# Small constants in two transfers, column sums two pairs later, and a new order of the mask steps at the end of start-up

### What does this kernel compute?

```python
def _L0_attn_ref(data, weight, mask):
    block_mask = mask.reshape(nb, 32, kb, 32).astype(jnp.float32).sum(axis=(1, 3)) > 0
    elem_mask = jnp.repeat(jnp.repeat(block_mask, 32, axis=0), 32, axis=1)
    return jnp.einsum('bsk,nk->bsn', data, weight * elem_mask)

def _L0_ffn_ref(x, W_base, b_base, lora_A, lora_B, router_W, router_b, domain_prior, active):
    y = jnp.einsum('bth,oh->bto', x, W_base) + b_base
    z = jnp.einsum('bth,erh->bter', x, lora_A[active])
    contribs = jnp.einsum('bter,eor->bteo', z, lora_B[active]) * SCALING
    logits = (jnp.einsum('bth,eh->bte', x, router_W) + router_b)[..., active]
    alpha = jax.nn.softmax(jnp.log(domain_prior[active] + EPS) + logits / GAMMA, axis=-1)
    return y + jnp.einsum('bteo,bte->bto', contribs, alpha)

# x (2, 8192, 4096), both weights 4096 x 4096
xn = _layernorm(x, axis=-1)
s = _L0_attn_ref(xn, weight, mask)
g = _silu(_L0_ffn_ref(xn, ...))
return x + s * g
```

### What does the change do?

The bias, the identity and the other small constant matrices come in one transfer of 128x328 words; it is issued after the first piece of base tile 0 has landed. The five expert indices ride with the other selection constants, so that there are two transfers and not four; a second copy of the identity is gone. In the start-up, the column sums of the first three base tiles are formed behind pairs 2, 6, 10 and 14 and not behind 0, 4, 8 and 12. In the last token tile, `bcast_rstd` and `zw_rows` stand one pair later, and the LoRA start stands two chunks of tile 1 later. On VectorE the two last reductions of mask 0 follow pairs 6 and 8 and not 3 and 5, `texp_evac(0)` follows pair 11 and not 13, and the first reduction of mask 1 stands ahead of `fin_stat(3)`.

```diff
-    cf = E(nc.sbuf_tensor("cf_sb", [128, 72], F32))
-    cb = E(nc.sbuf_tensor("cb_sb", [128, 640], BF16))
+    cst = E(nc.sbuf_tensor("cst_sb", [128, 328], F32))
+    cf = cst[:, 0:72]
+    cb = cst[:, 72:328].bitcast(BF16)
-    acti = E(nc.sbuf_tensor("acti", [128, 5], I32))
-    quart = cb[:, 512:640]
+    quart = ident_b
-    selc = gbuf[:, 0:54]
+    selc = gbuf[:, 0:59]
+    acti = gbuf[:, 54:59].bitcast(I32)
...
             y_pair(0, j)
-            if j % 4 == 0:
-                if j == 0:
-                    eng.wait_ge(init_c, 32)
+            if j % 4 == 2:
+                if j == 2:
+                    eng.wait_ge(init_c, 16)
                 for i in range(NI):
-                    tile_sum(pb[6][:, i:i + 1], y_tile(i), 2 * j, 2 * j + 8, opens=i == 0)
+                    tile_sum(pb[6][:, i:i + 1], y_tile(i), 2 * j - 4, 2 * j + 4, opens=i == 0)
...
             if j == 8:
                 bcast_mean(2)
-            if j == 10:
+            if j == 11:
                 bcast_rstd(2)
-            if j == 13:
+            if j == 14:
                 zw_rows(2)
-        y_chunks(1, 0, 4)
+        y_chunks(1, 0, 6)
         lora_start(2)
         lora(3, 2, False).then_inc(y_cl, 1)
-        y_chunks(1, 4, 12)
+        y_chunks(1, 6, 12)
         mask_sum(0)
...
                 if t == 3 and j == 13:
-                    texp_evac(0)
                     wm_mult(0, 0)
                 if t == 3 and j == 14:
                     wm_mult(0, 1)
                 if t < 3 and j in (9, 10, 11, 13):
                     y_evac(3 if j == 13 else j - 9, t - 1)
+                if t == 3 and j == 11:
+                    texp_evac(0)
                 if t == 3 and 11 <= j <= 13:
                     y_evac(j - 11, 2)
                 if t == 2 and j in (12, 14):
                     mask_red(0, j // 2 - 6)
-                if t == 3 and j in (3, 5):
-                    mask_red(0, (j + 1) // 2)
+                if t == 3 and j in (6, 8):
+                    mask_red(0, j // 2 - 1)
         y_evac(3, 2)
         wm_mult(0, 2)
         wm_mult(0, 3)
+        mask_red(1, 0)
         fin_stat(3)
...
-        for q in range(4):
+        for q in range(1, 4):
             mask_red(1, q)
...
         wm_mult(1, 1)
+        wm_mult(1, 2)
         s_evac(0, 2)
-        wm_mult(1, 2)
         wm_mult(1, 3)
...
         eng.dma_start(out=selc, in_=d_sel).then_inc(init_s, 16)
-        eng.dma_start(out=acti[:], in_=d_act).then_inc(init_s, 16)
-        eng.dma_start(out=cb[:], in_=d_cb).then_inc(init_c, 16)
-        eng.dma_start(out=cf[:], in_=d_cf).then_inc(init_c, 16)
         eng.wait_ge(sel_d, 9)
         eng.activation(lnp, prs2, AF.Ln).then_inc(lnp_d, 1)
+        cast_done(eng, "wb", 0, 0)
+        eng.dma_start(out=cst[:], in_=d_cst).then_inc(init_c, 16)
         for j in range(NP):
             square(0, j)
```

More of the change, by code:

```diff
@@ L141, in build_program @@
     d_rp = nc.dram_tensor("rp", [128, 512], F32, kind="ExternalInput").ap()
[L142 to L145, removed]
+    d_cst = nc.dram_tensor("cst", [128, 328], F32, kind="ExternalInput").ap()
+    d_sel = nc.dram_tensor("selc", [128, 59], F32, kind="ExternalInput").ap()
     d_out = nc.dram_tensor("out", [NN, NT, 128, TB], F32, kind="ExternalOutput").ap()
@@ L963, in vector_program @@
         eng.memset(lzv[:, :, 36:37], 1.0).then_inc(zero_d, 1)
-        eng.wait_ge(init_s, 32)
-        eng.tensor_copy(actf, acti[:]).then_inc(sel_d, 1)
+        eng.wait_ge(init_s, 16)
+        eng.tensor_copy(actf, acti).then_inc(sel_d, 1)
         eng.wait_ge(sel_d, 1)
@@ L1381 @@
     cf[:, 40:72] = bbase.reshape(NN, 128).T
-    cb = np.zeros((128, 640), BF)
+    cb = np.zeros((128, 512), BF)
     cb[:, 0:128] = np.eye(128)
@@ L1386 @@
     cb[:, 384 + 37] = 1
-    cb[:, 512:640] = rows[:, None] == rows[None, :]
-    selc = np.zeros((128, 54), np.float32)
+    selc = np.zeros((128, 59), np.float32)
     selc[:, 1:17] = np.arange(16)
@@ L1393 @@
     selc[:, 53] = (rows % 8) * 4 + rows // 32
+    selc[:, 54:59] = np.concatenate(
+        [np.broadcast_to(active.reshape(1, 4), (128, 4)), active[rows % 32 // 8][:, None]],
+        axis=1).view(np.float32)
     common = dict(
@@ L1400 @@
             rW.T.reshape(NK, 128, 16).transpose(1, 0, 2).reshape(128, 512)),
-        cf=cf, cb=cb, selc=selc,
-        actv=np.ascontiguousarray(np.concatenate(
-            [np.broadcast_to(active.reshape(1, 4), (128, 4)), active[rows % 32 // 8][:, None]],
-            axis=1)),
+        cst=np.concatenate([cf, cb.view(np.float32)], axis=1), selc=selc,
     )
```

### Where does the old version spend its time?

One profiled execution on the slowest core, in us unless ns is written; L12 is line 12 of the kernel. 1 busy time (PEld: TensorE's weight loads), 2 busy tenths in 40 slices (PEclk: granted clock), 3 DMA queues, 4 the chain that ended last, 5 costly groups with the idle time before them and its releaser, 6 DMA issues.

```text
span 1880.9 us, 27333 instructions; the slowest of 8 cores (1872.5 to 1880.9 us)
## 1 busy us (share of the span) xinstructions
PE 1827.9 (97%) x8812; PEld 830.9 (44%) x8988; DVE 1253.2 (67%) x2033; ACT 278.9 (15%) x321; POOL 390.2 (21%) x344
## 2 busy tenths in 40 slices
PE   4898999999999999999999999999999999999999
PEld 2343444444444444444444444444444444444444
DVE  3466565676676667676667677667667666767664
ACT  2444100111111111111111110111111111111110
POOL 3331321122121121111212111212112212211221
PEclk8999999999999999999999999999999999999999
DMA  9994585554455544455554455555445554445550
GB/s 144 149 176 115 157 253 190 153 145 131 152 160 158 162 148 134 137 168 158 160 154 128 141 157 168 157 151 147 135 147 161 158 161 148 134 138 168 157 157 34
DMA packets 103100, 284.61 MB, mean 151 GB/s; under 512 B 11824, under 2 KB 12208, under 8 KB 102960
## 3 DMA queue, kind: packets, MB, share of 16 engines
q1 hardware_dynamic: 53136, 193.22, 35.3%
q10 hardware_dynamic: 37584, 67.36, 11.1%
q0 software_dynamic: 12240, 22.29, 8.0%
HBM read 271.55 MB, written 33.55 MB: 162 GB/s over the span
## 4 chain that ended last, share of the span: by engine, by line
PE 92%; DMA 3%; issue 2%; DVE 2%; POOL 1%; ACT 0%; DVEq 0%; ACTq 0%; POOLq 0%
PE pb L516 44%; PE pb L537 41%; PE pb L408 2%; DMA xn<-xa 2%; DMA wbuf<-wbp 1%; PE pb L428 1%; PE pb L439 1%; PE pb L474 1%; PE pb L417 1%; PE pb L528 0%; POOL xres L1270 0%; DVE pooled L769 0%; DVE gbuf L919 0%; ACT gbuf L1189 0%; PE pb L453 0%
## 5 line engine op out<-in xcount | busy, mean ns | idle before, releaser
L516 PE MATMUL pb<-xn,wbuf 128*128 128x512 bf16 x3980 | 879.7, 379 | 5.4 <-DVE wbuf L797 0.8
L537 PE MATMUL pb<-xn,wbuf 128*128 128x512 bf16 x3509 | 776.3, 379 | 4.2 <-issue 0.5
L516 PEld LDWEIGHTS pb<-xn,wbuf 128*128 128x128 bf16 x4064 | 394.6, 98 | 472.8 <-issue 2.6
L537 PEld LDWEIGHTS pb<-xn,wbuf 128*128 128x128 bf16 x3584 | 346.1, 98 | 416.2 <-issue 6.3
L1270 POOL TENSOR_TENSOR xres<-xres,gbuf 128x512 f32<-128x512 f32 x127 | 190.3, 1498 | 730.0 <-DVE gbuf L937 724.4
L719 DVE TENSOR_TENSOR sb<-wbuf 128x512 f32<-128x512 bf16 x224 | 211.7, 945 | 157.2 <-ACT wbuf L1166 117.6
L1264 POOL TENSOR_TENSOR gbuf<-gbuf,rbc 128x512 f32<-128x512 f32 x128 | 151.8, 1187 | 653.9 <-ACT gbuf L1189 653.8
L1189 ACT ACTIVATE gbuf<-gbuf,cf_sb 128x512 f32<-128x512 f32 x128 | 92.0, 721 | 853.1 <-DVE gbuf L923 845.9
L1166 ACT CAST wbuf<-stage 128x1024 bf16<-128x1024 f32 x112 | 116.3, 1041 | 594.4 <-issue 518.4
L797 DVE TENSOR_TENSOR wbuf<-stage,texp 128x1024 bf16<-128x1024 f32 x128 | 158.2, 1239 | 2.6 <-DMA stage<-wp 1.6
L722 DVE TENSOR_TENSOR sb<-sb 128x256 f32<-128x256 f32 x224 | 141.7, 633 | 24.0 <-DVE sb L719 0.9
(11 more groups left out here) (118 smaller groups left out, 447.0 us busy)
## 6 DMA issues: line engine op xcount, KB each, us to landing
stage<-mkp SPq DMA_DIRECT2D x128, 512.0 KB, 4.7
stage<-wp SPq DMA_DIRECT2D x128, 512.0 KB, 4.6
stage<-wbp SPq DMA_DIRECT2D x112, 512.0 KB, 4.6
xres<-xa ACTq DMA_DIRECT2D x128, 256.0 KB, 3.2
out<-xres ACTq DMA_DIRECT2D x127, 256.0 KB, 2.5
xn<-xa POOLq DMA_DIRECT2D x64, 256.0 KB, 9.6
wbuf<-wbp POOLq DMA_DIRECT2D x12, 256.0 KB, 11.5
stage<-wbp POOLq DMA_DIRECT2D x4, 256.0 KB, 10.1
```

The costliest lines, as they stand in the source:

```text
L516: mm = eng.matmul(bank("s", i, t)[:], w[:, kc * 128:(kc + 1) * 128], xq(t, kc), start=kc == 0, stop=kc == NK - 1)
L537: mm = eng.matmul(bank("y", i, t)[:], w[:, kc * 128:(kc + 1) * 128], xq(t, kc), start=False, stop=kc == NK - 1)
```

### How fast was the old version?

| | before |
|---|---|
| median of 3 runs | 1883.07 us |
| all runs | 1882.32, 1883.07, 2261.28 us |
| profiled execution | 1882.47 us, span 1880.9 us |
| spans of the 8 cores | 1872.5 to 1880.9 us |
| TensorE busy | 1827.9 us (97%) |
| VectorE busy | 1253.2 us (67%) |
| ScalarE, GpSimd busy | 278.9 us (15%), 390.2 us (21%) |
| TensorE waits, 0 to 80 us | 15.0 us for x, 14.7 us for base weights |
| granted TensorE clock, 30 to 45 us | 0.73 |
| granted TensorE clock, 180 to 210 us | 0.93 |

### What was predicted before the run?

TensorE was taken to bound almost all of the kernel. Terms 5.8 + 1.2 + 0.7 = 7.7 us off 1883.07 gave 1875.4 us; with about a microsecond taken off the gain, 1876.5 us, range 1872 to 1882.

### What happened to the run time?

The edit hardly moved the run time (-0.49%).

| | before | after |
|---|---|---|
| median of 5 runs | 1882.32 us | 1873.33 us |
| profiled execution | 1882.47 us | 1871.8 us |
| its span, slowest core | 1880.9 us | 1870.4 us |
| TensorE busy | 1827.9 us (97%) | 1823.8 us (98%) |
| VectorE busy | 1253.2 us (67%) | 1252.4 us (67%) |

The ratio after to before is 0.9951, with a 95% interval of 0.9937 to 0.9965: the kernel became 9.2 us faster, give or take 2.6 us. The highest time of before (2261.28 us) and the highest of after (1949.05 us) come from disturbed runs, which the ratio leaves out.

What follows compares the result with a forecast made beforehand.

Steps and rivals of the forecast that it cites:

- The wait of 5.85 us: TensorE's wait for texp before the last token tile's statistics; texp ready at about 173.4 us, so 5.8 us gained whole.
- The clock: Eight matmuls starting at 182.00 us take 3.10 us, elsewhere 1.90 us; without the idle stretch ahead, 1.2 us comes back.
- The start: First 80 us, waits for x and base weights: fewer small-constant packets and first pieces let past, 0.7 us by estimate.
- The early mask reduction: On VectorE: its 1.2 us fits into the 7.29 us idle before the statistics copy at 196.78 us, eating up no gain.
- A microsecond was taken off for small new waits: Allowance on the whole kernel: about a microsecond added to 1875.4 us, giving 1876.5 us.
- nothing behind 200 us was said to move: After 250 us TensorE waits at most 0.5 us in total and the change touches nothing there; only the first 200 us can move.

### Why was the prediction right, and which sizes were off?

The prediction said 1876.5 us, with 1872 to 1882 us as its range; the kernel takes 1873.33 us. The main cause is the one it named: the place of one VectorE instruction. VectorE forms texp, the 0-or-1 mask of weight tile 0, and TensorE may not overwrite the mask sum with its statistics before that. VectorE runs its list in order, and two pairs of square additions and two evacuations of base tiles stood in front of texp, none of which TensorE needed then. With this one instruction moved ahead of them, and nothing else changed, the kernel took 1874.29 us where before took 1882.51 us beside it; with it moved back in the changed kernel, 1880.25 us.

Point by point:

- The wait of 5.85 us, taken whole. The prediction had texp ready before TensorE asks for it and counted the whole wait as gained. It fell to 0.58 us. The claim held where texp alone was moved (0.87 us early), but not in the changed kernel. There two mask reductions of 1.21 us each had been put later on VectorE, nearer to texp, and TensorE came to the place sooner because its waits for the copy of the broadcast mean (1.2 us) and for the scaled rows (0.3 us) were gone. No run separates the two. From the mask sum to the first statistics matmul it is 5.1 us in the changed kernel and 4.5 us with texp alone.
- The clock, put at 1.2 us. This is the term that was mis-sized: it measured 1.95 us as a mean over the cores and 2.05 us on core 0. The group of eight matmuls with 3.10 us where others take 1.90 us was counted, but the eight statistics matmuls just ahead of them also ran at the lower clock, 1.92 us where they take 1.05 us at full clock. 1.20 + 0.87 = 2.07 us. With the wait filled by 24 throwaway matmuls the same 2 us came back, though texp was as late as ever: the granted clock stayed at 1.00, and the kernel took 1880.26 us against 1882.47 us of before beside it (ratio 0.9978 to 0.9998). The page "TensorE: Matmul & The Clock Gate" of the Trainium skill, section "Why this matters for your kernels", advises against long idle gaps of TensorE between bursts of matmuls, since the clock then falls to half; this case's trace agrees, with a granted clock of 0.55 behind 5.85 us of idling.
- The start, put at 0.7 us. With the constants and column sums changed alone the kernel took 1881.47 us against 1882.51 us, ratio 0.9986 to 1.0006. The last product of the three base tiles together ended at a mean of 139.8 us over the cores with these alone, and at 140.3 us both before and in the changed kernel, and the mean span of the cores did not move (1877.1 us with and without them). The term lies within the interval but isn't shown; on the average core the start brought nothing that can be measured.
- The early mask reduction, said to fit into VectorE's idle time of 7.29 us ahead of the statistics copy. In the changed kernel that idle time is gone, as TensorE is sooner at the squares sum that the copy needs. The reduction runs straight into it, and VectorE copies 1.5 us behind the start of that sum where it copied 0.7 us behind it. TensorE had other matmuls to do and its trace shows no wait there. So the reduction cost nothing that shows, but not for the reason given. VectorE in the changed kernel:

```profile
185.93 1.21 DVE L768 TENSOR_REDUCE pooled<-stage 128x32 bf16<-128x1024 int32 x1
187.06 0.68 DVE L843 COPY sb<-pb 128x512 f32<-128x512 f32 x1
```

- What the prediction left out. The waits of 1.2 and 0.3 us in the last token tile's row steps (the matmuls that spread the mean, the inverse deviation and the LoRA rows) were not in the sum; later row steps on TensorE and later mask reductions on VectorE took both away, and the stretch before the mask sum fell from 25.7 to 24.0 us.
- A microsecond was taken off for small new waits, and nothing behind 200 us was said to move. What came, at 234 us, was one wait of 1.3 us for the mask reductions of weight tile 2, while 0.8 and 0.3 us of old waits between 200 and 250 us went; in the profiled spans of the slowest cores the time behind the last squares sum is the same, 1684.8 and 1684.9 us.

The forecast was 3.2 us too high. Of this, 0.75 us is the median of before from which it started (1883.07 us of three runs, where five gave 1882.32 us), 1.0 us the microsecond taken off, 0.8 us the clock, and about 1.1 us the row steps with the rest of the wait (1.7 us less before the mask sum, 0.6 us of wait left behind it); against these stands the 0.7 us for the start, which leaves 3.0 us. That the term for the start, which isn't shown, and the microsecond taken off nearly cancel is luck.

With the order at the end of the start-up changed but the start left as before, the kernel took 1874.28 us, no less than with texp alone (1874.29 us), although it reaches the last squares sum about 1.0 us sooner behind the last product of the three base tiles (1.7 us less before the mask sum, 0.6 us more behind it). Averaged over all cores and the runs that enter the ratios, its spans are 0.4 us shorter (1868.7 against 1869.1 us, four runs each), which is no more than single runs of one kernel differ by. Over the slowest cores of all profiles the time from that sum to the end varies from 1684.8 to 1687.2 us, so where the microsecond went is left open.

### What carries over to other kernels?

A wait of TensorE for an engine that is busy the whole time is a question of order: look at what stands ahead of the releasing instruction in that engine's list, and at whether any of it is needed as early. Cost the clock together with the wait, and count every group of matmuls behind the gap at the lower level, not only the most striking one; here 5.85 us of idling cost 7.9 us. When such a wait is gone, look again at who comes first: with TensorE sooner and the mask reductions nearer, 0.58 us of it was back. A term that lies in a phase bound by DMA, where the cores differ by almost 9 us among themselves (135.4 to 144.1 us at its end), needs the mean over all cores before it is believed.

### What did the runs show of the hardware?

VectorE's square additions, 0.42 us each when alone, took up to 1.20 us while GpSimd multiplied. VectorE and then GpSimd in the kernel after:

```profile
162.43 0.42 DVE L811 TENSOR_TENSOR lbp<-lbp,xres 128x512 bf16<-128x512 bf16 x1
166.26 0.43 DVE L813 TENSOR_TENSOR xres<-xres 128x512 bf16<-128x512 bf16 x1
166.79 1.20 DVE L811 TENSOR_TENSOR xres<-xres 128x512 bf16<-128x512 bf16 x1
168.09 1.20 DVE L813 TENSOR_TENSOR xres<-xres 128x512 bf16<-128x512 bf16 x1
169.39 0.42 DVE L811 TENSOR_TENSOR xres<-xres,gbuf 128x512 bf16<-128x512 bf16 x1
169.92 1.19 DVE L813 TENSOR_TENSOR xres<-xres,gbuf 128x512 bf16<-128x512 bf16 x1
```

```profile
164.72 1.16 POOL L1264 TENSOR_TENSOR gbuf<-gbuf,rbc 128x512 f32<-128x512 f32 x1 [23.33 <-ACT gbuf L1190]
166.27 2.73 POOL L1264 TENSOR_TENSOR gbuf<-gbuf,rbc 128x512 f32<-128x512 f32 x2 [0.40 <-ACT gbuf L1190]
169.39 1.44 POOL L1264 TENSOR_TENSOR gbuf<-gbuf,rbc 128x512 f32<-128x512 f32 x1 [0.39 <-ACT gbuf L1190]
```

At 162.43 us GpSimd does nothing. The three long additions each start while a multiplication runs, and end 0.3 us behind its end. The two short ones at 166.26 and 169.39 us start no later than the multiplication beside them; there it is the multiplication that is long, 1.43 us (the first of the two in its row) and 1.44 us where it takes 1.16 us at 164.72 us. The long additions stand shortly ahead of texp, and the 0.58 us that TensorE still waits is less than what one of them loses (1.20 - 0.42 = 0.78 us); no run here took the multiplications away, so it is not shown that the wait would go with them. The page "SBUF — State Buffer" of the Trainium skill, section "SBUF: two separate sides", says that VectorE, in an instruction with two inputs in SBUF, and GpSimd, in one that reads SBUF, share a pair of ports, and that whichever starts first holds it for its whole instruction; these rows agree with it, as the one that starts later is the one that grows.
